# A graph network kernel: half of each unit's first normalization goes from VectorE to ScalarE

## The diff under test

VectorE makes the shift, minus mean times inverse deviation, of all four graphs in one small operation, and normalizes graphs 0 and 1 as before. ScalarE normalizes graphs 2 and 3 as an Identity activation with that shift as bias and the inverse deviation as scale. It does so in step f == 3 of a slot, behind `leaky` of unit j+2 in its order. TensorE's first transposes wait for graphs 0 and 1 on one semaphore and for graphs 2 and 3 on another.

```diff
@@ sb / sem
+        shift_n1 = sb("shift_n1", [P, G])
+        s_shift = sem("n1_shift")
+        s_norm_act = sem("n1_norm_second_half")
@@ scalar
+            def normalize_half(k, l):
+                r = rank[k, l]
+                act.wait_ge(s_shift, r + 1)
+                for g in range(2, G):
+                    act.activation(xs[:, k % RS, g, :], xs[:, k % RS, g, :], ACT.Identity, bias=shift_n1[:, g:g + 1],
+                                   scale=rstd["n1"][:, g:g + 1]).then_inc(s_norm_act, 1)
@@ scalar, first_slot
                     if q == 2 and after:
+                        normalize_half(*after)
                         for part in range(KD):
                             nT_part(*after, part)
@@ scalar, slot
                     if f == 3 and later:
                         leaky(*later)
+                    if f == 3 and after:
+                        normalize_half(*after)
                     if f == 4 and after:
                         for part in range(KD):
                             nT_part(*after, part)
@@ tensor, turn_norm
                         if part == 0:
-                            pe.wait_ge(s_norm["n1"], r * G + g + 1)
+                            pe.wait_ge(s_norm["n1"] if g < 2 else s_norm_act, r * 2 + g % 2 + 1)
@@ vector
+            def normalize_half(k, l):
+
+                r = rank[k, l]
+                rows = xs[:, k % RS, :, :]
+                dve.wait_ge(s_rstd["n1"], r + 1)
+                dve.scalar_tensor_tensor(shift_n1[:, :], meanvar["n1"][:, :, 0], -1.0, rstd["n1"][:, :], ALU.mult, ALU.mult)\
+                   .then_inc(s_shift, 1)
+                for g in range(0, 2):
+                    dve.tensor_scalar(rows[:, g, :], rows[:, g, :], meanvar["n1"][:, g, 0:1],
+                                      rstd["n1"][:, g:g + 1], ALU.subtract, ALU.mult).then_inc(s_norm["n1"], 1)
@@ vector, first_slot and slot
-                normalize("n1", rank[after], xs[:, after[0] % RS, :, :])
+                normalize_half(*after)
```

## What the kernel has to compute

```python
x = _layernorm(x + _L0_gnn_ref(x, adj, ...))          # eight heads
# _L1_gnn_ref, for l in range(3):
    si = x @ attn_w[l, :d]
    sj = x @ attn_w[l, d:]
    scores = si[:, :, None] + sj[:, None, :] + attn_b[l]
    scores = jnp.where(scores >= 0, scores, 0.2 * scores)
    attn = jax.nn.softmax(jnp.where(mask, scores, -jnp.inf), axis=-1)
    agg = jnp.einsum('bij,bjd->bid', attn, x)
    h = layernorm(x + agg, g1[l], beta1[l])
    ff = jax.nn.gelu(h @ W1[l] + b1[l], approximate=False) @ W2[l] + b2[l]
    x = layernorm(h + ff, g2[l], beta2[l])
return _layernorm(x_in + x)
```

## The kernel as it stood

| | |
|---|---|
| median of 3 | 1784.55 us |
| lowest and highest | 1783.97 and 1785.54 us |
| profiled execution, its time | 1785.87 us |
| profiled execution, its span | 1784.0 us |
| TensorE busy | 1665.6 us (93%) |
| TensorE weight loads busy | 1424.8 us (80%) |
| VectorE busy | 1304.8 us (73%) |
| ScalarE busy | 1036.9 us (58%) |
| GpSimd busy | 844.4 us (47%) |

### Profiler output for the unedited kernel

One profiled execution on the slowest core, in us unless ns is written; L12 is line 12 of the kernel. 1 busy time (PEld: TensorE's weight loads), 2 busy tenths in 40 slices (PEclk: granted clock), 3 DMA queues, 4 the chain that ended last, 5 costly groups with the idle time before them and its releaser, 6 DMA issues.

```text
span 1784.0 us, 27606 instructions
## 1 busy us (share of the span) xinstructions
PE 1665.6 (93%) x8353; PEld 1424.8 (80%) x8353; DVE 1304.8 (73%) x4974; ACT 1036.9 (58%) x2494; POOL 844.4 (47%) x1001
## 2 busy tenths in 40 slices
PE   4776999999999999999999999999999999999995
PEld 3775888888887888888887888888888778888884
DVE  2467687768679886866869797685868887666776
ACT  4567666665665566566566656656755644353430
POOL 1321444544554544454454445444645545464563
PEclk8566899999999999999999999999999999999998
DMA  5333011102011120201111121111110100000001
GB/s 190 115 97 118 31 42 43 36 12 73 7 43 54 37 78 16 69 7 43 42 42 48 37 60 31 43 42 43 41 31 20 43 25 19 12 12 7 13 13 36
DMA packets 60980, 78.85 MB, mean 44 GB/s; under 512 B 8712, under 2 KB 36640, under 8 KB 60832
## 3 DMA queue, kind: packets, MB, share of 16 engines
q1 hardware_dynamic: 60288, 76.54, 14.0%
q10 hardware_dynamic: 416, 0.52, 0.1%
q0 software_dynamic: 128, 0.02, 0.0%
HBM read 68.31 MB, written 8.75 MB: 43 GB/s over the span
## 4 chain that ended last, share of the span: by engine, by line
PE 70%; DVE 13%; ACT 11%; issue 4%; POOL 2%; DMA 1%; SPq 0%; POOLq 0%; ACTq 0%; DVEq 0%
PE bank L885 27%; PE bank L763 8%; PE bank L765 8%; PE bank L764 8%; PE bank L830 5%; ACT w L621 4%; PE bank L805 4%; PE bank L849 4%; PE bank L818 3%; DVE w L1043 2%; DVE xs L1112 2%; PE bank L858 2%; ACT w L611 1%; ACT w L644 1%; DVE stats_n L1098 1%
## 5 line engine op out<-in xcount | busy, mean ns | idle before, releaser
L885 PE MATMUL bank<-w,gelu 128*128 128x256 f32 x3072 | 730.6, 381 | 2.3 <-DVE xs L1182 2.1
L885 PEld LDWEIGHTS bank<-w,gelu 128*128 128x128 f32 x3072 | 571.6, 190 | 82.9 <-DVE xs L1182 5.1
L661 ACT ACTIVATE gelu<-bank,bias 128x512 f32<-128x512 f32 x384 | 263.8, 687 | 550.6 <-PE bank L765 548.6
L763 PE MATMUL bank<-nT_hi,w_hi 128*128 128x512 f32 x768 | 372.6, 485 | 29.4 <-ACT gelu L661 18.4
L764 PE MATMUL bank<-nT_lo,w_hi 128*128 128x512 f32 x768 | 303.9, 396 | 0.0
L765 PE MATMUL bank<-nT_hi,w_lo 128*128 128x512 f32 x768 | 303.9, 396 | 0.0
L484 POOL TENSOR_TENSOR rstd_n<-vareps_n,half_neg 128x4 f32<-128x4 f32 x96 | 108.2, 1127 | 317.6 <-DVE vareps_n L1106 317.6
L508 POOL TENSOR_TENSOR xs<-xs,gamma 128x256 f32<-128x256 f32 x192 | 150.8, 786 | 156.0 <-PE bank L858 156.0
L1043 DVE CUSTOM_DVE_ANT_0 w<-w,edge 128x128 f32<-128x128 f32 x704 | 211.3, 355 | 17.5 <-DMA w<-head_terms 16.8
L1032 DVE TENSOR_TENSOR nT_lo<-bank,nT_hi 128x512 fp32r<-128x512 f32 x96 | 61.8, 685 | 220.0 <-ACT nT_hi L655 220.0
L621 ACT ACTIVATE w<-w,top,edged 128x128 f32<-128x128 f32 x512 | 203.2, 481 | 0.0
(11 more groups left out here) (106 smaller groups left out, 2382.7 us busy)
## 6 DMA issues: line engine op xcount, KB each, us to landing
w<-head_terms SPq DMA_DIRECT2D x128, 256.0 KB, 4.1
w<-unit_terms SPq DMA_DIRECT2D x48, 256.0 KB, 3.3
xin<-in_x_dram SPq DMA_DIRECT2D x16, 512.0 KB, 5.8
out_dram<-xs SPq DMA_DIRECT2D x16, 512.0 KB, 3.3
adj_in<-in_adj_dram SPq DMA_DIRECT2D x16, 256.0 KB, 6.0
w<-in_L_gnn_W_dram SPq DMA_DIRECT2D x3, 1024.0 KB, 7.7
unit_terms<-endsT SPq DMA_DIRECT2D x192, 0.5 KB
xs<-in_L_gnn_W_dram SPq DMA_DIRECT2D x4, 512.0 KB, 7.9
```

The lines of the kernel that those rows point to most:

```text
L661: act.activation(gelu[:, e % RG, :], up_bank[f % 2][:, :], ACT.Gelu, bias=bias1[:, l * FT + f:l * FT + f + 1]).then_inc(s_g, 1)
L763: pe.matmul(dst, a_hi, b_hi, start=first, stop=False)
L885: mm = pe.matmul(half(down_bank[g], g), gelu[:, e % RG, c], w2[:, l, f, :], start=f == 0 and g % 2 == 0, stop=f == FT - 1 and g % 2 == 1)
```

## A guess before measuring

The prediction took TensorE to set the time in the steady part. Stalls of +16 us in ordinary slots, less perhaps 4 us regained in late slots, summed to +12 us: 1796 us, in 8 of 10 cases between 1787 and 1807 us.

## Timing with the edit

The kernel now needs 1.6% more time.

The changed kernel took 1812.03 us, the kernel before 1784.26 us beside it: a ratio of 1.0155, 95% interval [1.0142, 1.0167], 27.8 us slower. The forecast was 1796 us, with a range from 1787 to 1807 us.

A forecast was written before the change was run, and what follows sets the result against it.

The forecast's parts named there:

- VectorE's half had slack: Ordinary slot: VectorE finished normalizing all four graphs near 822.8 us, TensorE transposed from 831.02 us, so 8 us of slack.
- The stall of an ordinary slot: TensorE's third transpose waits about 0.7 us for ScalarE's two passes, in 23 slots: +16 us.
- units with a projection or without heads lose nothing: About 12 slots that also project a group, giving TensorE over 1 us more, lose little; slots without heads lose nothing.
- the late slots: Slots behind a finished group: VectorE saves about 1.4 us, ScalarE adds 0.85 us; perhaps 4 of 11.0 us come back.
- The rival in the prediction: VectorE's relief removes most waits over several late slots, later waits absorb the transpose stall: about 1776 us; faster had chance 0.12.

## Looking back

### Why the prediction was right in sign and wrong in size

A unit is one layer of a group of four graphs (48 in all), and in each slot of the pipeline one unit's normalized graphs are transposed by TensorE. On ScalarE `head_leaky` and `leaky` are two steps of 1.27 us each that prepare the scores of other graphs. Twenty units are called ordinary here; units 11, 13, 23, 25 and 35 are the late ones, in slots behind a finished group, where VectorE's work is late.

The main cause of the 27.8 us: the change put TensorE's transposes behind ScalarE's head_leaky and leaky steps and behind about 1 us of new passes, at the one point of the slot where ScalarE has no slack. With the same passes moved one step earlier, into ScalarE's idle time, the kernel took 1782.69 us against 1783.24 us before, so the loss comes from the place. By the distance between the transposes of one unit and those of the next, 17.4 us were lost in the ordinary units and 8.3 us in the late ones. The better place is not quite free: with VectorE's relief alone, and ScalarE's passes left out, the kernel took 1779.91 us, 2.8 us less.

**VectorE's half had slack.** The prediction said that VectorE had normalized 8 us before the transposes, so that relieving it pays nothing in an ordinary slot. This held: with the relief alone, and ScalarE's part left out, the ordinary units kept their distances to 0.02 us, and the kernel was 3.3 us faster over all 48 units.

**The stall of an ordinary slot.** It was forecast as 0.7 us in 23 slots, 16 us. TensorE did stand between its transposes until ScalarE's two passes had ended: eight transposes that took 1.03 us from first to last took 1.90 us. It was 0.87 us in 20 slots, 17.4 us. Of the sum this is the part whose mechanism held; that the product came so near is in part luck, as the count was too high and the stall too short (25 turns grew longer, 5 of them in late units). Behind such a stall TensorE lost nothing more, as the prediction said. The pass was taken too short: 0.4 to 0.45 us was estimated from a pass of the same shape out of a bank. The group of the new passes (mean 590 ns) and that of the pass it was estimated from, both in the changed kernel:

```profile
L659 ACT ACTIVATE xs<-xs,shift_n,rstd_n 128x256 f32<-128x256 f32 x96 | 51.9, 590 | 0.0
...
L603 ACT ACTIVATE xh<-bank 128x256 f32<-128x256 f32 x64 | 24.1, 376 | 64.8 <-PE bank L818 64.8
```

The new pass reads both its bias and its scale from memory, the other neither, and the other has its input in a bank. The Trainium skill, page "ScalarE: Activation LUTs", section "What ACT_TABLE_LOAD costs", gives 280 ns plus 0.833 ns per element with a bias by pointer, 93 ns more for each further pointer operand, and says that passes one behind another overlap by 93 ns. Worked out from that page, as an estimate, it is 586 ns for one and 493 ns from start to start; this trace agrees, with 590 ns for one and 1.08 us for two.

**That units with a projection or without heads lose nothing.** This held: their distances are the same to 0.02 us, for instance 27.95 us before and after for units without heads.

**The step that failed: the late slots.** In the slots behind a finished group VectorE's chain is late, and the prediction let the change win 4 us there, since VectorE saves 1.4 us on it and ScalarE adds 0.85 us. They lost 8.3 us. The wait that it read, 0.51 us at unit 13, was the mildest of the five that make up the 11.0 us; those at units 11, 23 and 35 were 3.23 us each. Of the 25.7 us of the two kinds of slot the prediction had the 17.4 us nearly right, and the late slots with the wrong sign. Two things were missed.

First, the wait was moved on TensorE's own queue. In the kernel before, the copies of the transposed graphs (nT_hi by ScalarE, the rest nT_lo by VectorE) depended on the late chain, but the transposes did not; TensorE did its transposes and a down-projection and waited behind them. The change made the transposes themselves wait for ScalarE, whose order has head_leaky and leaky ahead, and head_leaky was itself waiting for VectorE's maxima. The down-projection, which had filled the wait, now stood behind it. With nothing but that order imposed on the kernel before (TensorE's third transpose waits for leaky, no work moved), it took 1790.77 us against 1783.24 us, and the units 11, 23 and 35 grew by 6.6 us, where the change costs 7.4 us there. With the change undone in the five late units alone, the loss fell from 27.8 to 21.0 us.

At unit 11, whose first transpose began at 550.54 us before and at 556.34 us in the changed kernel, this can be split. The first nT_lo, before and after:

```profile
555.70 1.29 DVE L1032 TENSOR_TENSOR nT_lo<-bank,nT_hi 128x512 fp32r<-128x512 f32 x2 [2.30 <-ACT nT_hi L655]
```

```profile
562.16 0.69 DVE L1045 TENSOR_TENSOR nT_lo<-bank,nT_hi 128x512 fp32r<-128x512 f32 x1 [3.39 <-ACT nT_hi L665]
```

It began 5.16 us after the first transpose before and 5.82 us after it in the changed kernel, 0.66 us later. But the up-projection began 2.86 us later, as the down-projection had to run first, and that took 3.06 us from start to start in a stretch with a granted clock of 0.50, the lower level of 1.2 GHz, where at full clock it takes about 1.5 us. TensorE had stood for 3.8 us just before. The kernel before paid such a spell as well, behind its wait of 3.23 us, with a granted clock of 0.64 over the stretch of the same length; so only part of the 1.5 us is new. The Trainium skill, page "TensorE: Matmul & The Clock Gate", section "The HAM clock gate (the "warmup" mystery)", tells of these two levels, the lower one after idleness, and this trace agrees: the granted clock was 1.00 in the 4 us ahead of the stop and 0.50 behind it.

Second, the 1.4 us that VectorE saves didn't arrive. VectorE in that slot, before (timeline):

```profile
545.76 3.17 DVE L1112 TENSOR_SCALAR xs<-xs,meanvar_n,rstd_n 128x256 f32<-128x256 f32 x4
...
548.85 0.82 DVE L1043 CUSTOM_DVE_ANT_0 w<-w,edge 128x128 f32<-128x128 f32 x1
...
549.60 0.28 DVE L1043 CUSTOM_DVE_ANT_0 w<-w,edge 128x128 f32<-128x128 f32 x1
...
549.82 0.82 DVE L1043 CUSTOM_DVE_ANT_0 w<-w,edge 128x128 f32<-128x128 f32 x1
...
550.89 0.16 DVE L1151 SCALAR_TENSOR_TENSOR neg<-max,sd 128x4 f32<-128x4 f32 x1
...
552.18 1.28 ACT L611 ACTIVATE w<-w,ends 128x128 f32<-128x128 f32 x4 [3.86 <-DVE max L1043]
```

and in the changed kernel:

```profile
551.56 0.68 DVE L1133 SCALAR_TENSOR_TENSOR shift_n<-meanvar_n,rstd_n 128x4 f32<-128x4 f32 x1
...
552.17 1.15 DVE L1136 TENSOR_SCALAR xs<-xs,meanvar_n,rstd_n 128x256 f32<-128x256 f32 x2
...
553.23 0.81 DVE L1056 CUSTOM_DVE_ANT_0 w<-w,edge 128x128 f32<-128x128 f32 x1
...
554.19 0.80 DVE L1056 CUSTOM_DVE_ANT_0 w<-w,edge 128x128 f32<-128x128 f32 x1
...
554.92 0.82 DVE L1056 CUSTOM_DVE_ANT_0 w<-w,edge 128x128 f32<-128x128 f32 x1
...
555.78 0.63 DVE L1175 SCALAR_TENSOR_TENSOR neg<-max,sd 128x4 f32<-128x4 f32 x1
...
557.54 1.28 ACT L614 ACTIVATE w<-w,ends 128x128 f32<-128x128 f32 x4 [3.43 <-DVE max L1056]
```

The first masked maximum begins 3.09 us after the start of the normalization before and 1.67 us after. But ScalarE's head step, released by the maxima, begins 1.64 us after the first transpose before (552.18 against 550.54) and 1.20 us after it now (557.54 against 556.34): 0.44 us of 1.4 reached it. With the relief alone it was the same: the three waits of 3.23 us became 2.81, 2.77 and 2.77 us. The slow form of VectorE's operations (0.8 us for a maximum of 0.28 us, 0.68 us for a tiny operation that takes 0.16 us elsewhere) goes with GpSimd at work, which was busy 3.82 us of the 4.00 us from 546.5 us in the kernel before. Behind the normalization stand four maxima and two tiny operations, ahead of the maxima that ScalarE's head step needs. Two of these four took 0.82 us before; three took 0.80 to 0.82 us in the changed kernel, and the first tiny operation took 0.63 us for 0.16 us. With that this stretch takes 3.34 us where it took 2.35 us: the 1.0 us that is missing of the 1.4 us. The Trainium skill, page "GPSIMD Engine Reference", section "Specifications", lists GpSimd's interface to SBUF as shared with VectorE in instructions with two SBUF inputs or in a two-port mode. That is compatible with these rows, but no run here took GpSimd away, so the cause of the slow form is not shown. Against the 0.44 us stood 0.98 us of new ScalarE passes on the same chain.

**The rival in the prediction**, that VectorE's relief would run down the chain and give 1776 us, didn't come. The relief alone gave 3.3 us, with the waits for nT_lo at 8.4 us against 11.0 us.

What stays open: 2.3 us of the 8.3 us in the late units were still there when the change was undone in them, 1.4 us of them at unit 35. How TensorE's slow spells fell there may be the reason, but it wasn't isolated. Each of these distances comes from one trace, and a single late unit differs by about 1 us between traces without a run that shows why: with the relief alone unit 35 was 0.8 us longer than before, and with the passes one step earlier 0.4 us shorter. The first unit's 0.8 us, where ScalarE's half stands in the start-up's order, wasn't isolated either.

### What to carry to other kernels

Before work is handed to an engine with the lower busy share, look at the stretch between that engine's last free moment and the time at which the result is wanted: here 1 us there cost 0.87 us in each of 20 slots, and the same 1 us one step earlier left the whole kernel at its old time. A hand-over also ties the consumer to everything that stands ahead of the work in the new engine's order; ask what that waits for in the worst slot, and what useful work of the consumer is behind the new wait instead of ahead of it. Price a relief by the waits that it can end: 11.0 us of waits for nT_lo stood in the whole trace, and 3.3 us were to be had.

### What the runs showed of the hardware that was not expected

- A ScalarE pass over 128x256 with bias and scale from memory took 590 ns, one of the same shape out of a bank with neither 376 ns.
- The same 8 matmuls of the down-projection took 1.89 us at a granted clock of 1.00 and 3.62 us at 0.50 behind a stop of 3.8 us, so this stop cost more than its own length.
- Using Identity between Prelu and Gelu brought no table load: both kernels have 46 loads at the line of the exponential and 47 at that of the gelu, 1283 ns each. The Trainium skill, page "ScalarE: Activation LUTs", section "Table sets: the hidden batching unit", says that cheap functions such as identity are in every set, and the trace agrees.
